# Row sums of two chunks in one run of four quarter products, in a fused attention and mixture-of-experts kernel

## The edit

The row sums of a pair's second chunk are no longer taken at unit 0 of the next pair, but at that pair's unit 4, together with its first chunk: four products with 32 columns of ones, one for each head of each chunk, into the four quarters of one PSUM bank. `sumf` is therefore read at unit 4, and GpSimd waits for that before it writes `sumf` anew. VectorE inverts both chunks together and normalises and splits both contexts, the second chunk's first. The last pass's last pairs keep the old way. In the last pass GpSimd makes the low parts of two expert weights after unit 9's mask instead of unit 5's place; at the start of the expert stage some VectorE and ScalarE steps are put in another order.

```diff
 # TensorE
+            def row_sums_together(n, p, before):
+                pe.wait_ge(pool_summed, POOL_SUMS * (2 * n + p) + SUMMED[2])
+                pe.wait_ge(ctx_read, 4 * n + 2 * p + 1)
+                if before:
+                    pe.wait_ge(dve_summed, DVE_SUMS * (2 * n + p))
+                for quarter in range(0 if before else 2, 4):
+                    acc = (sumf, sum0)[quarter // 2]
+                    mm = pe.matmul(SUM[0][32 * quarter:32 * (quarter + 1), :], ones[:, 0:32], acc[:, quarter % 2, :],
+                                   start=True, stop=True, skip_group_check=True)
+                mm.then_inc(sums_done, 1)
...
             def chunk_sums(n, g, b, u, first, last):
                 p, v = divmod(u, PU)
-                if v == 0 and not (first and b == 0 and p == 0) and not (last and b == B - 1 and p == 1):
-                    row_sums(n - (p == 0), 1 - p, 1)
-                if v == 4:
+                alone = last and b == B - 1
+                if alone and u == 0:
+                    row_sums(n - 1, 1, 1)
+                if alone and v == 4:
                     row_sums(n, p, 0)
+                if not alone and v == 4:
+                    row_sums_together(n, p, not (first and b == 0 and p == 0))
 # GpSimd, full_sums
                 if v == 4:
-                    if not isinstance(n, int) or n >= 1 or p == 1:
-                        wait_apart(pool, sums_done, 4 * n + 2 * p, pool_passed)
+                    if last_pass_of(n):
+                        wait_apart(pool, sums_done, 4 * n + 2 * p - ALONE, pool_passed)
+                    elif not isinstance(n, int) or n >= 1 or p == 1:
+                        wait_apart(pool, sums_done, 2 * n + p + 1, pool_passed)
                     for h in range(2):
                         summed_add(None, done, sumf[:, h, :], by_head(u - 1)[:, h, :], by_head(u)[:, h, :])
...
-                            if u == PU + 5:
+                            if u == PU + 9:
                                 pool.wait_ge(sel_ready, 1)
                                 pool.memset(CT[:].bitcast(F32), 0.0).then_inc(ct_zero, 1)
                                 expert_weights_low(0)
 # VectorE
+            def inverses_together(n, p, before):
...
+                own.add(dve.transpose(TS[rows, :], SUM[0][rows, :]))
+                own.wait()
+                for quarter in range(0 if before else 2, 4):
+                    inverse = slice(16, 32) if quarter >= 2 else slice(0, 16)
+                    for at in (2 * (quarter % 2), 2 * (quarter % 2) + 1):
+                        own.add(dve.reciprocal(SUM[0][32 * at:32 * (at + 1), inverse],
+                                               squares[32 * quarter:32 * (quarter + 1), :, 0]))
+                own.wait()
+                for to, inverse in ((TS, SUM[0][:, 0:16]), (TS0, SUM[0][:, 16:32])):
+                    if before or to is TS0:
+                        own.add(dve.transpose(to.rearrange("p (s j) -> p s j", j=32),
+                                              inverse.unsqueeze(2).broadcast_to([P, CH // 32, 32])))
+            def normalise_together(n, p, b, before):
...
+                if before:
+                    own.add(dve.tensor_tensor(SUM[0], CX[:, 1, :], TS, ALU.mult))
...
+                    split_context(SUM[0], 1 - p, 1 + (b if p == 1 else 1 - b))
+                    dve.wait_ge(split_done, m)
+                own.add(dve.tensor_tensor(SUM[0], CX[:, 0, :], TS0, ALU.mult))
...
+                split_context(SUM[0], p, 0)
...
                         before = not (first and b == 0 and p == 0)
-                        if before:
-                            inverse_sums(m - 1, 1)
-                            normalise(n - (p == 0), 1 - p, b if p == 1 else 1 - b)
...
-                        inverse_sums(m, 0)
-                        normalise_in_psum(n, p)
+                        inverses_together(n, p, before)
+                        normalise_together(n, p, b, before)
                         diagonal_sums(n, p, 0)
...
             weigh(0)
+            gates_read(0, 0, PS[:, 5, :])
             add_out(B * G - 1, 1, 1)
-            gates_read(0, 0, PS[:, 5, :])
```

More of the change, by code:

```diff
@@ L164, in build @@
         EO.append(sb(att, "EO1", [P, 2, CH]))
-        TS = EO[1][:, 0, :]
+        TS, TS0 = EO[1][:, 0, :], EO[1][:, 1, :]
         WOr = sb(att, "WOr", [P, 2, D])
@@ L310, in by_head, with last_pass_of @@
             return PR[:, u % NP, :].rearrange("p (h s) -> p h s", h=2)[:, :, a:z]
+        ALONE = 2 * B * G - 3
+        def last_pass_of(n):
+            return isinstance(n, int) and n == B * G - 1
         def summed(n, u):
@@ L592, in context @@
                         if CHUNK_START[v] == 0:
-                            pe.wait_ge(split_done, m - 1)
+                            pe.wait_ge(split_done, 2 * (m // 2) - 1 if isinstance(m, int) else 4 * n + 2 * p - 1)
+                        elif last_pass_of(n):
+                            pe.wait_ge(sums_read, 2 * n + p - ALONE)
                         else:
-                            pe.wait_ge(sums_read, 2 * n + p)
+                            pe.wait_ge(ctx_read, 4 * n + 2 * p)
                 for hh, t, s0, w, col in unit_pieces(v):
@@ L778, in first_chunk @@
                         router_by_tokens(1, spare)
-                    if j in (15, 16):
+                    if j in (16, 17):
                         pe.wait_ge(lg_read, 2)
-                        if j == 16:
+                        if j == 17:
                             pe.wait_ge(cbT_read, 3)
-                        transpose_gates(1, j - 15, spare)
+                        transpose_gates(1, j - 16, spare)
             first_gate_up(0)
@@ L805, in roots, with normalised @@
                 act.activation(std[:, t0:t0 + blocks], vareps[:, t0:t0 + blocks], ACT.Sqrt).then_inc(std_ready, 1)
-            def normalised(i, t0, src, dst, signal):
+            def normalised(i, t0, src, dst, signal, blocks=TPC):
                 act.wait_ge(ln_ready, i + 1)
-                for t in range(TPC):
+                for t in range(blocks):
                     b = t0 + t
@@ L903, in context_copied, with new_x_normalised @@
                 act.copy(CX[:, c % 2, :], CTX[c % 2]).then_inc(ctx_read, 1)
-            def new_x_normalised(b, half):
-                t0 = HB * b + TPC * half
-                normalised(NX + 2 * b + 1, t0, lambda t: X2[:, t0 + t, :], lambda t: yacc[:, t0 + t, :], xn_ready)
+            def new_x_normalised(b, block, blocks):
+                t0 = HB * b + block
+                normalised(NX + 2 * b + 1, t0, lambda t: X2[:, t0 + t, :], lambda t: yacc[:, t0 + t, :], xn_ready, blocks)
             def exponential(n, u):
@@ L939, in body @@
                             if u == 17:
-                                new_x_normalised(0, 0)
+                                new_x_normalised(0, 0, TPC)
                             if u == 18:
@@ L944, in body @@
                             if u == 19:
-                                new_x_normalised(0, 1)
+                                new_x_normalised(0, TPC, TPC)
             capped(0, 0)
@@ L974, in hidden @@
                 act.activation(sg[units(j), j % 2, :], PS[units(j), 3 * (j % 2), :], ACT.Silu).then_inc(silu_done, 1)
-                if not started and j == 1:
+                if not started and j == 2:
                     roots(NX + 2, HB, HB)
-                if not started and j == 4:
+                if not started and j == 5:
                     roots(NX + 3, HB, HB)
@@ L991, in chunk @@
                         spare = PS[:, 5, :]
-                        if j in (5, 6):
-                            new_x_normalised(1, j - 5)
+                        if 6 <= j < 10:
+                            new_x_normalised(1, 2 * (j - 6), 2)
                         if 7 <= j < 11:
@@ L1075, in first_chunk_sums @@
                 if part == 0:
-                    if not isinstance(m, int) or m >= 2:
-                        wait_apart(pool, sums_done, m - 1, pool_passed)
+                    if last_pass_of(n):
+                        wait_apart(pool, sums_done, m - 1 - ALONE, pool_passed)
+                    elif not isinstance(m, int) or m >= 2:
+                        wait_apart(pool, sums_done, 2 * n + p, pool_passed)
                     else:
@@ L1276, in inverse_sums @@
             def inverse_sums(m, c):
-                dve.wait_ge(sums_done, m + 1)
-                if not isinstance(m, int) or m >= 1:
-                    own.wait()
+                dve.wait_ge(sums_done, m + 1 - ALONE)
+                own.wait()
                 squares = TS.rearrange("p (s j) -> p s j", j=32)
@@ L1286, in inverse_sums @@
                 own.add(dve.transpose(SUM[c].rearrange("p (s j) -> p s j", j=32), squares[:, :, 0:1].broadcast_to([P, CH // 32, 32])))
+            def inverses_together(n, p, before):
+                dve.wait_ge(sums_done, 2 * n + p + 1)
```

(61 more changed lines are left out.)

## What the kernel has to compute

```python
scores = (jnp.einsum('bhsd,bhtd->bhst', q, k) + alibi) / math.sqrt(D_HEAD)
scores = 30.0 * jnp.tanh(scores / 30.0)
probs = jax.nn.softmax(jnp.where(causal, scores, -jnp.inf), axis=-1)
ctx = jnp.einsum('bhst,bhtd->bhsd', probs, v)
...
x = x + layernorm(attention(layernorm(x)))
x = x + layernorm(experts(layernorm(x)))   # top 2 of 8, and a shared one
```

## Baseline

| | |
|---|---|
| median of 3 runs | 1258.97 us (1258.82 to 1259.24) |
| profiled execution, its span | 1260.13 us, 1258.4 us |
| TensorE busy | 1196.9 us (95%) |
| VectorE busy | 834.5 us (66%) |
| ScalarE busy | 768.7 us (61%) |
| GpSimd busy | 601.1 us (48%) |
| share of TensorE in the chain that ended last | 83% |

### Profiler output for the unedited kernel

The page is one execution under the profiler, slowest core; times in us unless marked ns, Lnnn a source line. Parts: engine busy times, 40 slices in busy tenths (PEclk is TensorE's granted clock), DMA queues, the critical chain, the costliest instruction groups (busy, mean ns, idle before and its releaser), DMA issues.

```text
span 1258.4 us, 20883 instructions
## 1 busy us (share of the span) xinstructions
PE 1196.9 (95%) x6448; PEld 836.1 (66%) x6448; DVE 834.5 (66%) x1333; ACT 768.7 (61%) x992; POOL 601.1 (48%) x646
## 2 busy tenths in 40 slices
PE   5998999999999999999999999999788999999996
PEld 4764566666666666566665656666367878888885
DVE  7747678577685776857758577586867465454554
ACT  4465676676866767767677676777945534242333
POOL 2455665765756766567575675657613400000000
PEclk9998999999999999999999999999999999999998
DMA  4594332523415234252351423524102200000000
GB/s 163 229 291 114 94 84 60 144 51 93 98 48 138 50 92 110 51 123 50 92 125 46 113 63 80 134 48 122 39 34 75 77 1 18 1 17 0 0 17 17
DMA packets 56519, 100.68 MB, mean 80 GB/s; under 512 B 25449, under 2 KB 31977, under 8 KB 56073
## 3 DMA queue, kind: packets, MB, share of 16 engines
q1 hardware_dynamic: 56475, 100.14, 30.0%
HBM read 34.89 MB, written 14.81 MB: 39 GB/s over the span
## 4 chain that ended last, share of the span: by engine, by line
PE 83%; DVE 5%; ACT 4%; issue 3%; POOL 3%; DMA 1%; SPq 1%; ACTq 0%; POOLq 0%; DVEq 0%
PE PS L460 31%; PE PS L597 18%; PE PS L575 11%; PE PS L576 10%; PE PS L730 7%; PE PS L613 5%; ACT PR L913 1%; POOL sumf L1070 1%; ACT PR L889 1%; PE PS L717 1%; DVE yacc L1524 1%; POOL PR L1061 1%; DMA X<-in_x 1%; SPq L369 1%; DVE yacc L1526 1%
## 5 line engine op out<-in xcount | busy, mean ns | idle before, releaser
L889 ACT ACTIVATE PR<-PS 128x1024 f32<-128x1024 f32 (+1 forms) x320 | 300.0, 938 | 236.5 <-PE PS L576 235.6
L913 ACT ACTIVATE PR<-PR 128x1024 f32<-128x1024 f32 (+1 forms) x320 | 312.5, 977 | 0.0
L597 PE MATMUL PS<-PR,VS 128*64 128x512 f32 (+3 forms) x1536 | 283.3, 495 | 10.9 <-POOL PR L1061 10.7
L575 PE MATMUL PS<-QSa,KKa 128*128 128x512 f32 (+3 forms) x768 | 268.3, 361 | 6.5 <-ACT PR L889 6.5
L576 PE MATMUL PS<-QSb,KKb 68*128 68x512 f32 (+3 forms) x768 | 255.0, 348 | 0.0
L1061 POOL TENSOR_SCALAR_AFFINE_SELECT PR<-PR 128x256 f32<-128x256 f32 x256 | 119.3, 481 | 189.7 <-ACT PR L913 189.7
L597 PEld LDWEIGHTS PS<-PR,VS 128*64 128x64 f32 x1536 | 98.7, 137 | 160.2 <-issue 127.4
L575 PEld LDWEIGHTS PS<-QSa,KKa 128*128 128x128 f32 x768 | 146.5, 191 | 85.6 <-ACT PR L889 46.0
L460 PE MATMUL PS<-XTh,WF 128*128 (+1 forms) x528 | 179.6, 400 | 2.1 <-DVE yacc L1526 1.6
L1070 POOL TENSOR_TENSOR sumf<-sumf,PR 128x512 f32<-128x512 f32 x128 | 160.6, 1285 | 7.7 <-ACT PR L913 7.7
L576 PEld LDWEIGHTS PS<-QSb,KKb 68*128 68x128 f32 x768 | 146.7, 191 | 14.2
(11 more groups left out here) (151 smaller groups left out, 2090.9 us busy)
## 6 DMA issues: line engine op xcount, KB each, us to landing
QSa<-ST SPq DMA_DIRECT2D x256, 128.0 KB, 2.4
QSb<-ST SPq DMA_DIRECT2D x128, 128.0 KB, 2.4
KKa<-ks_scratch SPq DMA_DIRECT2D x64, 128.0 KB
WFr<-in_wf SPq DMA_DIRECT2D x17, 384.0 KB, 3.1
ks_scratch<-ST SPq DMA_DIRECT2D x6, 1024.0 KB, 4.0
v_scratch<-V SPq DMA_DIRECT2D x2, 2048.0 KB, 7.3
KKb<-ks_scratch SPq DMA_DIRECT2D x32, 128.0 KB
VS<-v_scratch SPq DMA_DIRECT2D x16, 256.0 KB, 3.0
```

Of the source, the lines that this page charges most:

```text
L575: pe.matmul(dst, KKa[b][:, keys], QSa[:, 2 * p + hh, q], start=True, stop=False)
L597: mm = pe.matmul(CTX[s0 // CH][DH * hh:DH * (hh + 1), s0 % CH:s0 % CH + w], VS[b][:, t, :], PR[:, u % NP, col:col + w], start=v in CHUNK_S ...
L889: act.activation(PR[:, u % NP, 0:w], SC[:, u % 2, 0:w], ACT.Tanh, scale=1.0 / (CAP * DH ** 0.5)).then_inc(tanh_done, 1)
L913: act.activation(PR[:, u % NP, 0:w], PR[:, u % NP, 0:w], ACT.Exp, scale=CAP).then_inc(exp_done, 1)
```

## A guess before measuring

TensorE, busy 95% of the attention span, was taken to set the pace, so its waits go straight into the end. Sum: 1259 - 30 + 73 + 5 - 7 = 1300 us; predicted 1299 us, range 1278 to 1314.

## Measured

Slower: a run takes 14.7% more time than it did.

The changed kernel took 1444.8 us (median of 4 runs, 1438.5 to 1447.1) against 1258.9 us: a ratio of 1.147, 95% interval 1.144 to 1.150. The profiled execution took 1438.5 us with a span of 1436.8 us. The forecast was 1299 us, 1278 to 1314: the right direction, a fifth of the size.

The account below looks back on a forecast made before the run.

Parts of the forecast that it names:

- GpSimd's wait would make TensorE wait at unit 7's mask: Attention: GpSimd starts sums of units 4 to 6 only after the joined run; TensorE waits 3.9 or about 1.0 us.
- The failing step: Whole kernel: adding the terms to the old time, 1259 - 30 + 73 + 5 - 7 = 1300 us.
- 73 us for masks: Attention, unit 7's context product: waits of 3.9 us in second pairs, about 1.0 in first, fifteen of each, 58 + 15.
- 5 for late buffers: Attention: VectorE's joined chain may cost some 5 us more through late probability buffers.
- The forecast's own terms for the lag: GpSimd after the joined run: three sums 7.6 us, then unit 7's mask 0.40; mask about 8.2 us after the run.
- VectorE's joined chain: Attention, VectorE: about 8 us long, estimated from the single chains; may cost some 5 us.
- The saved runs: Attention, TensorE: a two-product run counted 0.95 us with its gap; 31 joined runs save about 30 us.
- four quarters cost about as much as two halves: Joined row-sum run on TensorE: if four quarter products take no longer than two halves, about 30 us are saved.
- The last pass and the experts: End: expert weights no longer precede masks (longest mask wait 4.7 us); with reordered gates, 7 us won.
- The way in which it was said to end faster: Attention: GpSimd catches up before unit 7, absorbing the wait; about 1222 us; chance of faster 0.09.

## Review

### Why the prediction was right in direction and far too low

The main cause of the measured 186 us: GpSimd must not overwrite the second-chunk sums before the joined row-sum run has read them, four units into the next pair. It starts its sums late, masks and probability buffers come late, TensorE idles for one to two microseconds twice in a pair, and its clock then falls to half for a part of each pass. Giving those sums a second buffer, with all else of the change left in, took the time from 1444.8 to 1307.9 us; adding the wait alone to the old kernel took it from 1259.2 to 1388.1.

By stretch, the loss lies in the attention passes ahead of the last one: 951 us where it was 775. Three terms make these 176 us. Idle time of TensorE: 105.8 - 11.3 = 94.5. The clock: the same products took 747.2 us at full clock, in a variant with the second buffer and a shortened VectorE chain, and 845.2 here, at a mean of 0.88, so 98. Fewer row-sum products: 747.2 - 763.7 = -16.5. With the last pass (-4) and the experts (+8) that makes 180, against 178.4 between the two profiled spans.

The forecast of 1299 us was 30 us won by the removed runs, 73 lost by waits for masks, 5 by late probability buffers, and 7 won at the end.

- **That GpSimd's wait would make TensorE wait at unit 7's mask, and that this outweighs the saved runs: right.** In the traced pairs GpSimd started after the joined run (632.81, after an idle time of 6.86 us) and the product of unit 7 waited 1.74 us in a first pair and 2.04 us in a second.
- **The failing step: the sum took every other duration at its old value.** It charged idle time alone and kept TensorE's products at full clock. The clock at 1.2 GHz after idle stretches cost about 98 us, the largest term of the loss. Where an estimated 74 us of products that nobody reads were put in the place of idle time, the kernel was 56 us faster (1388.3 us) and the clock 0.98 in place of 0.88 in this stretch. TensorE: Matmul & The Clock Gate in the Trainium skill, section "What's actually happening", knows two levels, 1.2 and 2.4 GHz; the windows of this trace agree, at 0.50 or 1.00 except where the clock changes.
- **The size of the idle time, 73 us for masks and 5 for late buffers, together 78: too low, and wrongly divided.** It was 94.5 us more than before. In the attention passes ahead of the last, the wait for masks grew from 5.3 to 58.2 us, 53 and not 73. The wait for tanh, held by late buffers, grew from none to 44.9 us, and not by 5: this is the second term that was far too small. In a second pair part of the lag moved to tanh, and the half clock spent part of it on slower products, so that the wait for the mask was 2.04 us and not 3.9; in a first pair it was 1.74 us and not 1.0. The forecast's own terms for the lag (7.6 and 0.4 us) make 8.0 us and not the 8.2 it used, which is 6 us of its 73.
- **VectorE's joined chain, put at 8 us and at 5 us of loss: mis-sized.** It takes about 10 us (632.67 to 642.70); its eight small reciprocals alone take 2.28, one of 128x16 took 0.26. With GpSimd's wait gone, two reciprocals in place of eight, with the move of the inverses between the quarters left out, took the time from 1307.9 to 1258.3 us, 50 us.
- **The saved runs, put at 30 us: mis-sized.** The joined run takes 1.00 us, not 0.90; 29 runs are gone (64 before, 30 joined and 5 old ones after) and not 31; and TensorE's busy time fell by 16.5 us at full clock. These lengths and counts would give an estimated 23 us; where the other 7 went was not traced. The idea that four quarters cost about as much as two halves was right.
- **The last pass and the experts, put at 7 us won: wrong.** The last pass won 4 us (72 to 68), and the expert stage, where instructions were put in another order, lost 8 (319 to 327). It took 326 to 327 us in all kernels with this order, and 320 where the wait alone was added to the old kernel. Which of its moves costs the 8 us was not tried.

The way in which it was said to end faster, that GpSimd catches up before unit 7, did not come about: its three sums took 7.9 us (632.81 to 640.69), no less than before. With the second buffer and the shortened chain the attention passes took 766 us against 775, so without its two losses the change would win little there, and the expert stage gave it back.

These are VectorE's rows of the changed kernel, the chain of a second pair (L1328: the reciprocals; L1343 and L1350: context times inverse), with the start of the sum that had to wait for it:

```profile
632.67 0.72 DVE L1323 STREAM_TRANSPOSE EO<-PS 128x512 f32<-128x512 f32 x1 [1.85 <-PE PS L634]
633.42 2.28 DVE L1328 RECIPROCAL PS<-EO 32x16 f32<-32x16 f32 x8
...
637.17 1.17 DVE L1343 TENSOR_TENSOR PS<-CX,EO 128x512 f32<-128x512 f32 x1
...
639.92 1.33 DVE L1350 TENSOR_TENSOR PS<-CX,EO 128x512 f32<-128x512 f32 x1
...
642.01 0.69 DVE L1383 TENSOR_TENSOR CTl<-PS,CTh 128x512 fp32r<-128x512 f32 x1
642.62 1.88 DVE L1392 TENSOR_TENSOR sumf<-PR,sumf 128x1024 f32<-128x1024 f32 x1
```

### What to carry to other kernels

When reads are joined into one later run, look at who overwrites what the run reads: the saved product was worth less than 1 us per pair, and the buffer it held for four more units cost most of 186 us (137 came back with a second one). Where TensorE has been busy without a break, new idle time costs more than itself, because the clock may fall after it. By how much differs: here 94.5 us of idle time came with 98 us of slower products, in the old kernel with the wait alone 90.8 us came with 37. Size an engine's lag through all its consumers (masks, free buffers), not through the first one found. Many small instructions on VectorE can cost more than few large ones: eight reciprocals of 32x16 took 2.28 us, two of 128x16 in their place 0.37.

### What was not expected of the hardware

Idle stretches of 1 to 2 us, two in a pair of some 30 us, were enough for the clock to go to half, in the traced pass once for about 13 us and once for about 3; the old kernel's rarer waits in the same passes (5.3 us in 7 waits for masks, one of 5.9 us) left it at 0.99. They do not always have this price. With GpSimd's wait alone added to the old kernel TensorE idled nearly as long in those passes (102.1 us against 105.8), again mostly in stretches of 1 to 2.3 us, and the clock was 0.96 and not 0.88. What makes the difference stays open.

The product of context and inverse on VectorE, with two operands in SBUF, took 1.17 and 1.33 us while GpSimd was adding, and GpSimd's four sums 5.41 us in place of 5.02. With a second buffer for the sums, where GpSimd's sums were over by then, the same product took 0.70; GpSimd's idle times around it are in these rows, VectorE's product first:

```profile
514.13 0.70 DVE L1356 TENSOR_TENSOR PS<-CX,EO 128x512 f32<-128x512 f32 x1
```

```profile
513.01 0.41 POOL L1091 TENSOR_SCALAR_AFFINE_SELECT PR<-PR 128x256 f32<-128x256 f32 x1 [0.19 <-ACT PR L943]
516.30 1.37 POOL L1091 TENSOR_SCALAR_AFFINE_SELECT PR<-PR 128x256 f32<-128x256 f32 x1 [2.89 <-ACT PR L943]
```

The Trainium skill, SBUF — State Buffer, section "SBUF: two separate sides", says that a VectorE instruction with two SBUF inputs and a GpSimd instruction that reads SBUF exclude each other; the numbers agree. The old normalisation had one operand in PSUM and took 0.69 to 0.70 us.
